# Weight preparation and the first batch's attention in one block, with the expert weights divided in half-width pieces

### Which function is being tuned?

```python
x = L0_attn_x                                   # [4, 1024, 256]
x = _layernorm(x + _L0_attn_ref(x, ...))        # 16 query heads of 16, 4 key heads, rotary, tanh cap, softmax
x = _layernorm(x + _L0_ffn_ref(x, ...))         # weights made ternary from their mean absolute value
x = _layernorm(x + _L1_attn_ref(x, ...))        # scan
x = _layernorm(x + _L1_ffn_ref(x, ...))
x = _layernorm(x + _L2_attn_ref(x, ...))        # retention
x = _layernorm(x + _L2_ffn_ref(x, ...))         # attention; Wa scaled by the roots of w_std and w_rec
x = _layernorm(x + _L3_attn_ref(x, ...))
x = _layernorm(x + _L3_ffn_ref(x, ...))         # 8 experts (w13, w2), top 2, and a shared one
...
def _L0_attn_ref(x, Wq, Wk, Wv, Wo, bo, q_norm_w, k_norm_w):
    ...
    att = jnp.einsum('bhqd,bhkd->bhqk', q, k) / math.sqrt(D)
    att = jnp.where(causal[None, None], att, -jnp.inf)
    att = SOFT_CAP * jnp.tanh(att / SOFT_CAP)
    att = jax.nn.softmax(att, axis=-1)
```

### What was edited?

`setup` and its block are gone. A class `Preparation` yields the same work in steps, woven into the block of the first `Front`. Nine tensors and the tokens are loaded first; the query weights, the first rotary tables and two masks are made from them, and a semaphore (`begun`) then lets the other engines start. Everything else is placed by numbers among the steps of the attention, whose segments stand at 33 + 2.7 x segment. The pieces have up to 1152 columns (15 of them in place of 8), their high parts are made by VectorE, and the piece's subtraction stays on GpSimd.

```diff
-CUT = 2304
+CUT = 1152
         front_consts = (ident, W["identf"], negk)
         with ExitStack() as c, Core(nc) as core:
-            setup(nc, c, core, W, WH, RAW, dram, ident, negq, negk, ones, BIAS, diag, NA, e50, eps, ROPE, scratch)
-        with ExitStack() as c, Core(nc) as core:
             raw, low = raw_and_low(nc, c, "first_xt", [P, KC, T])
             xt_sent = core.sem("first_xt_sent")
+            made = Preparation(nc, c, core, W, WH, RAW, dram, ident, negq, negk, ones, BIAS, diag, NA, e50, eps, ROPE,
+                               scratch)
             front = Front(nc, c, core, "first", raw, low, (xt_sent, 16), (WH["w0qkv"], W["w0qkv"]), Y, front_consts,
                           e50, ROPE[0], lambda s: s)
             with nc.Block() as block:
                 @block.sync
                 def _(sp):
+                    made.load_first(sp)
                     sp.dma_start(raw[:, :, :], dram["xt"][:, :, 0:T]).then_inc(xt_sent, 16)
+                    made.load_rest(sp)
                     for h in range(NCH):
                         at = slice(h * NT // NCH, (h + 1) * NT // NCH)
                         sp.dma_start(X[:, at, :], dram["x"][:, at, :]).then_inc(x_loaded[h], 16)
+                    made.cut_weights(sp)
 
                 @block.tensor
                 def _(pe):
-                    weave(front.tensor(pe))
+                    weave(made.tensor(pe), front.tensor(pe))
 
                 @block.vector
                 def _(dve):
-                    weave(front.vector(dve))
+                    weave(made.first(dve), made.rest(dve), made.high(dve), front.vector(dve))
 
                 @block.scalar
                 def _(act):
-                    weave(front.scalar(act))
+                    weave(made.scalar(act), front.scalar(act))
 
                 @block.gpsimd
                 def _(pool):
-                    weave(front.gpsimd(pool))
+                    weave(made.begin(pool), made.low(pool), front.gpsimd(pool))
...
-def setup(nc, c, core, W, WH, RAW, dram, ident, negq, negk, ones, BIAS, diag, NA, e50, eps, ROPE, scratch):
...
-            for i, piece in enumerate(pieces):
-                w = cut_width(piece)
-                act.wait_ge(cut_loaded[i % 2], 16 * (i // 2 + 1))
-                if i >= 2:
-                    act.wait_ge(cut_stored[i % 2], 32 * (i // 2))
-                nc.scalar.activation(cuts[1][i % 2][:, 0:w], cuts[0][i % 2][:, 0:w], ACT.Copy).then_inc(cut_high, 1)
...
+class Preparation:
+
+
+    FIRST = ("identf", "w0qkv", "qkw0", "cos0", "sin0", "negk", "wstd", "wrec", "alog")
+    HIGH_AT, LOW_AT, EVERY = 40.0, 46.0, 12.0
+
...
+        self.pieces = [(n, k, a, min(a + CUT, w)) for n, w in (("wup", UPW), ("w2", 3 * C)) for k in range(KC)
+                       for a in range(0, w, CUT)]
+        self.pieces += [("wdn", None, a, min(a + CUT // C, NCK)) for a in range(0, NCK, CUT // C)]
+        self.cuts = [[sb(f"cut_{x}{i}", [P, CUT], dt) for i in range(2)] for x, dt in (("r", F32), ("h", FR), ("l", FR))]
...
+        self.early = {n: everything[n] for n in self.FIRST}
+        self.later = {n: t for n, t in everything.items() if n not in self.FIRST}
+        self.all_loaded = 16 * (len(self.later) + 1)
...
+    def load_first(self, sp):
+        for n, t in self.early.items():
+            sp.dma_start(t[tuple(slice(None) for _ in t.shape)], self.dram[n]).then_inc(self.first_loaded, 16)
+
+    def load_rest(self, sp):
+        for n in TERN:
+            sp.dma_start(self.TR[n][:, :, :], self.dram[n]).then_inc(self.tern_loaded, 16)
+        for n, t in self.later.items():
+            sp.dma_start(t[tuple(slice(None) for _ in t.shape)], self.dram[n]).then_inc(self.loaded, 16)
+        sp.dma_start(self.WS[:, :, :], self.dram["wa"]).then_inc(self.loaded, 16)
+
+    def cut_weights(self, sp):
+        pieces, cuts, scratch = self.pieces, self.cuts, self.scratch
+
+        def store(i):
+            w = self.width(pieces[i])
+            sp.wait_ge(self.cut_low, i + 1)
             for x, t in (("h", cuts[1]), ("l", cuts[2])):
+                sp.dma_start(self.place(scratch[f"{pieces[i][0]}_{x}"], pieces[i]),
+                             f32(t[i % 2][:, 0:w])).then_inc(self.cut_stored[i % 2], 16)
+
+        for i, piece in enumerate(pieces):
+            if i >= 2:
+                sp.wait_ge(self.cut_low, i - 1)
+            w = self.width(piece)
+            sp.dma_start(cuts[0][i % 2][:, 0:w], self.place(self.dram[piece[0]], piece)).then_inc(
+                self.cut_loaded[i % 2], 16)
+            if i:
+                store(i - 1)
+            if i == 6:
+                sp.wait_ge(self.tern_cut, len(TERN))
+                for n in TERN:
+                    sp.dma_start(scratch[n], f32(self.TW[n][:, :, :])).then_inc(self.kept, 16)
...
+    def begin(self, eng):
+        yield 6.0
+        eng.wait_ge(self.begun, 1)
+
+    def tensor(self, pe):
+        yield 0.0
+        pe.wait_ge(self.begun, 1)
+        yield 44.0
+        pe.wait_ge(self.red, 1)
+        self.nc.tensor.matmul(self.ps[:, :], self.onesf[:, :], self.A[:, :], start=True, stop=True).then_inc(
+            self.summed, 1)
+
+    def scalar(self, act):
+        yield 6.0
+        act.wait_ge(self.begun, 1)
+        yield 17.5
+        act.wait_ge(self.scales, 1)
+        self.nc.scalar.activation(self.SC[:, 0:2, :], self.SC[:, 0:2, :], ACT.Sqrt).then_inc(self.rooted, 1)
+        yield 40.0
+        self.nc.scalar.activation(self.NA[:, :], self.W["alog"][:, :], ACT.Exp).then_inc(self.al, 1)
+
+    def low(self, pool):
+        for i, piece in enumerate(self.pieces):
+            yield self.LOW_AT + self.EVERY * i
+            w = self.width(piece)
+            pool.wait_ge(self.cut_high, i + 1)
+            self.nc.gpsimd.tensor_tensor(self.cuts[2][i % 2][:, 0:w], self.cuts[0][i % 2][:, 0:w],
+                                         f32(self.cuts[1][i % 2][:, 0:w]), ALU.subtract).then_inc(self.cut_low, 1)
+
+    def high(self, dve):
+        for i, piece in enumerate(self.pieces):
+            yield self.HIGH_AT + self.EVERY * i
+            w = self.width(piece)
+            dve.wait_ge(self.cut_loaded[i % 2], 16 * (i // 2 + 1))
+            if i >= 2:
+                dve.wait_ge(self.cut_stored[i % 2], 32 * (i // 2))
+            high_part(self.nc, self.cuts[1][i % 2][:, 0:w], self.cuts[0][i % 2][:, 0:w]).then_inc(self.cut_high, 1)
+
...
+    def first(self, dve):
+        nc, W, PR, SC = self.nc, self.W, self.PR, self.SC
+        links = Links(dve, self.link)
+        yield 0.0
+        links(nc.vector.memset(self.onesf[:, :], 1.0))
+        links(nc.vector.memset(self.zeros[:, :], 0.0))
+        links(nc.vector.tensor_copy(self.ones[:, :], self.onesf[0:LOW + 1, :]))
+        links(nc.vector.memset(self.e50[:, :], E50))
+        links(nc.vector.memset(self.eps[:, :], LN_EPS))
+        dve.wait_ge(self.first_loaded, 16 * len(self.early))
+        cut_in_two(nc, links, self.WH["w0qkv"][:, :, :], W["w0qkv"][:, :, :], self.RAW["w0qkv"][:, :, :])
+        links(nc.vector.tensor_copy(self.ident[:, :], W["identf"][:, :]))
+        links(nc.vector.tensor_copy(self.negk[:, :], PR["negk"][:, :]))
+        self.turn_tables(links, 0)
+        dve.sem_inc(self.begun, 1)
+        links(nc.vector.tensor_scalar(SC[:, 2, :], PR["wrec"][:, :], 0.1, None, ALU.is_gt))
+        links(nc.vector.tensor_scalar(SC[:, 0, :], PR["wstd"][:, :], 1e-8, None, ALU.max))
+        nc.vector.tensor_scalar(SC[:, 1, :], PR["wrec"][:, :], 1e-8, None, ALU.max).then_inc(self.scales, 1)
+
+    def rest(self, dve):
+        nc, W, PR, SC, A, A2, NW, WS, wa = self.nc, self.W, self.PR, self.SC, self.A, self.A2, self.NW, self.WS, self.wa
+        links = Links(dve, self.rest_link)
+        yield 34.0
+        dve.wait_ge(self.tern_loaded, 16 * len(TERN))
+        w1, w2 = self.TR["w0f1"][:, :, :], self.TR["w0f2"][:, :, :]
+        links(nc.vector.tensor_reduce(A[:, 0:1], w1, AX.XY, ALU.add, apply_absolute_value=True))
+        yield 38.0
+        nc.vector.tensor_reduce(A[:, 1:2], w2, AX.XY, ALU.add, apply_absolute_value=True).then_inc(self.red, 1)
+        yield 50.0
+        dve.wait_ge(self.summed, 1)
+        links(nc.vector.tensor_scalar(A[:, :], self.ps[:, :], 1.0 / (FF * C), 0.7, ALU.mult, ALU.mult))
+        links(nc.vector.tensor_scalar(A2[:, :], A[:, :], -1.0, None, ALU.mult))
+        for j, (n, w) in enumerate(zip(TERN, (w1, w2))):
+            nw = NW[:, :].rearrange("p (a n) -> p a n", a=w.shape[1])
+            yield 54.0 + 15.0 * j
+            links(nc.vector.tensor_scalar(nw, w, A2[:, j:j + 1], None, ALU.is_le))
+            yield 59.0 + 15.0 * j
+            links(nc.vector.tensor_scalar(w, w, A[:, j:j + 1], None, ALU.is_ge))
+            yield 64.0 + 15.0 * j
+            nc.vector.tensor_tensor(self.TW[n][:, :, :], w, nw, ALU.subtract).then_inc(self.tern_cut, 1)
+            dve.wait_ge(self.tern_cut, j + 1)
+        yield 84.0
+        dve.wait_ge(self.loaded, self.all_loaded)
```

(174 more changed lines are left out.)

### What did one profiled run look like?

The page is one execution under the profiler, slowest core; times in us unless marked ns, Lnnn a source line. Parts: engine busy times, 40 slices in busy tenths (PEclk is TensorE's granted clock), DMA queues, the critical chain, the costliest instruction groups (busy, mean ns, idle before and its releaser), DMA issues. The chain is left out here.

```text
span 4251.8 us, 80658 instructions
## 1 busy us (share of the span) xinstructions
PE 3450.7 (81%) x30440; PEld 2509.3 (59%) x30546; DVE 2382.5 (56%) x5530; ACT 1960.0 (46%) x3124; POOL 957.8 (23%) x1688
## 2 busy tenths in 40 slices
PE   0678978697997887869898798887889879786998
PEld 0455755475765565547666575564666557555676
DVE  5326558565444566755554545866454364585656
ACT  1684236443665334634367423553446643264431
POOL 2300114223220203321321011323132102143212
PEclk9898989798998798969899889897999879798899
DMA  8001000100211100010120100001012110001012
GB/s 306 12 21 60 6 1 1 53 2 31 76 33 41 60 6 1 1 52 2 53 71 29 63 26 6 2 13 41 1 68 66 46 60 6 1 2 43 1 53 95
DMA packets 52147, 160.29 MB, mean 38 GB/s; under 512 B 7718, under 2 KB 9128, under 8 KB 47176
## 3 DMA queue, kind: packets, MB, share of 16 engines
q1 hardware_dynamic: 51784, 155.41, 10.2%
HBM read 132.71 MB, written 22.68 MB: 37 GB/s over the span
## 5 line engine op out<-in xcount | busy, mean ns | idle before, releaser
L759 DVE TENSOR_REDUCE a_MX<-a_S 128x1 f32<-128x512 f32 (+2 forms) x864 | 445.8, 551 | 79.5 <-PE a_S L576 61.1
L703 ACT ACTIVATE a_P<-a_S 128x1024 f32<-128x1024 f32 (+1 forms) x360 | 333.8, 939 | 301.5 <-PE a_S L549 301.4
L572 PE MATMUL a_S<-a_KT,a_QT 96*128 96x512 bf16 (+2 forms) x864 | 303.0, 362 | 65.4 <-DVE a_MX L759 55.6
L1303 ACT ACTIVATE next_a_P<-next_bank 128x1024 f32<-128x1024 f32 (+1 forms) x240 | 225.3, 939 | 237.8 <-PE next_bank L1231 196.9
L549 PE MATMUL a_S<-a_QT,a_KT 99*128 99x128 bf16 (+6 forms) x1680 | 291.8, 281 | 3.8 <-ACT a_P L703 2.6
L2653 POOL TENSOR_TENSOR h_hl<-h_g,h_hh 128x512 fp32r<-128x512 f32 (+1 forms) x102 | 131.0, 1285 | 453.3 <-DVE h_hh L119 453.3
L1310 ACT ACTIVATE next_a_P<-next_a_P 128x1024 f32<-128x1024 f32 (+1 forms) x240 | 231.4, 966 | 0.0
L612 PE MATMUL a_O<-a_P,a_Vh 128*32 128x128 f32 (+1 forms) x5184 | 225.2, 276 | 3.6 <-POOL a_P L313 1.2
L313 POOL TENSOR_SCALAR_AFFINE_SELECT a_P<-a_P 128x128 f32<-128x128 f32 (+2 forms) x360 | 126.4, 363 | 377.5 <-ACT a_P L703 357.1
L612 PEld LDWEIGHTS a_O<-a_P,a_Vh 128*32 128x32 f32 (+1 forms) x5184 | 182.0, 118 | 24.0 <-issue 11.4
L1255 PE MATMUL next_bank<-next_a_P,next_a_Vh 128*32 128x128 f32 x3456 | 152.0, 292 | 54.2 <-ACT next_a_P L1310 38.2
(11 more groups left out here) (1145 smaller groups left out, 10002.4 us busy)
## 6 DMA issues: line engine op xcount, KB each, us to landing
h_shares<-gates SPq DMA_DIRECT2D x48, 256.0 KB, 4.4
f3uph<-cut_wup_h SPq DMA_DIRECT2D x12, 768.0 KB, 5.6
f3upl<-cut_wup_l SPq DMA_DIRECT2D x12, 768.0 KB, 7.2
f_w0f<-tern_w0f SPq DMA_DIRECT2D x6, 1024.0 KB, 6.7
f3dnh<-cut_wdn_h SPq DMA_DIRECT2D x15, 384.0 KB, 3.4
f3dnl<-cut_wdn_l SPq DMA_DIRECT2D x15, 384.0 KB, 4.0
X<-in_x SPq DMA_DIRECT2D x8, 512.0 KB, 3.7
out_tokens<-X SPq DMA_DIRECT2D x8, 512.0 KB, 2.6
```

Of the source, the lines that this page charges most:

```text
L572: last = nc.tensor.matmul(dst, QT[0:ROWS, u, 0, qb * P:(qb + 1) * P], KT[0:ROWS, u if kper else 0, 0, a * P:e * P], start=True, stop=(e <= ...
L703: nc.scalar.activation(Pb[(u * NS + s) % NPB][:, 0:w], src[:, 0:w], ACT.Exp, scale=50.0 if cap else scale).then_inc(exp_done, 1)
L759: nc.vector.tensor_reduce(MX[:, qb, (a // 4):(a // 4) + 1], S1[(u * NC + ci) % 2][:, 0:(e - a) * P], AX.X, ALU.max).then_inc(mx_taken, 1)
L1303: nc.scalar.activation(self.Pb[g % self.NPB][:, 0:w], self.Sp[g % 2][:, 0:w], ACT.Tanh, scale=0.25 / 50.0).then_inc(self.tanh_done, 1)
```

### How long did it take before?

| | |
|---|---|
| median of 3 runs | 4235.55 us (4234.55 to 4242.62) |
| profiled execution: time, span | 4253.49 us, 4251.8 us |
| TensorE clock granted, mean | 0.897 |
| busy share of the span: PE, DVE, ACT, POOL | 81%, 56%, 46%, 23% |
| DMA over the span | 160.29 MB, 38 GB/s |

### What happened to the run time?

Change in run time: -2.4%.

| | before | after |
|---|---|---|
| median, first measurement | 4238.31 us (4 runs, 4234.55 to 4242.62) | 4136.68 us (4 runs, 4130.84 to 4142.85) |
| median, a second chip | 4221.09 us (21 runs, 4202.55 to 4246.03) | 4140.26 us (6 runs, 4130.38 to 4145.37) |
| profiled execution: time, span | 4253.49, 4251.8 us | 4133.78, 4132.1 us |
| TensorE clock granted, mean | 0.897 | 0.905 |

The ratio is 0.976 (95% interval 0.9741 to 0.9779) in the first measurement and 0.9806 (0.978 to 0.9832) on the second chip.

What follows compares the result with a forecast made beforehand. The prediction took ScalarE's tanh and exp to bound the attention. Its sum was 4235.5 - 96 (early start) + 16 (late VectorE turns) = 4155.5, given as 4155 us, range 4138 to 4185, with chance 0.96 of faster by over 0.2%.

Steps and rivals of the forecast that it cites:

- The early start: Start of the changed stage: ScalarE begins at about 11 us in place of 107.28, so some 96 us go.
- ScalarE as the bound: Attention: bound by ScalarE's tanh and exp, 132.24 us busy in a stretch of 136; rounding moves to VectorE, about 9 us.
- The price of late VectorE turns: Attention: each head's output must leave PSUM before ScalarE's next scores; late VectorE turns cost 16 us.
- those two engines exclude each other: Attention: VectorE and GpSimd never work together, so old work and preparation hold them 127 of 136 us.
- The forecast's strongest way to slower: VectorE, in order, stands at 13 pieces for about 8 us each: 104 us, 4243.5 in all; slower had chance 0.02.
- The level of the rest: Whole kernel: the sum starts from 4235.5 us before the change, and only the changed stage's terms alter it.

### Why the prediction held in the stage and missed the time

The prediction was 4155 us, 80 less than before, in a range of 4138 to 4185. The first measurement gave 4136.68, just below the range.

**The main cause.** The preparation of the weights, 94 us of VectorE, GpSimd and DMA work in which ScalarE was busy for some 15 us, now runs beside an attention that ScalarE bounds, and so disappears almost whole. ScalarE starts at 10.69 us in place of 107.28; the attention grows by 10.4 us; the stage is 85.7 us shorter. With the same block and the same early start, but the preparation put behind the attention, the kernel took 4217.85 us against 4221.09 of the kernel before: without the overlap there is no measurable gain.

The work that was moved is two jobs. One is the dividing of the expert weights: VectorE rounds a piece, GpSimd subtracts, the DMA loads and stores. The other preparation is VectorE's alone: the ternary weights, the biases, the later tables, `wa`.

**The early start, right.** Forecast: ScalarE at about 11 us, 96 us gone. Measured: 10.69 and 96.59.

**ScalarE as the bound, right.** With the rounding of the pieces given back to ScalarE the stage grew by 12.6 us, about what 14336 columns cost at 2.12 us per 2304 (13.2 us). On VectorE the rounding is beside the path.

**The price of late VectorE turns, too high.** Forecast 16 us, worked out from an occupation of 127 of 136 us as if VectorE and GpSimd never worked together; measured 10.9 (10.4 in the attention, 0.5 ahead of it and behind it). The step that failed here is "those two engines exclude each other", taken for all of VectorE's work. Part of that work is free of it. Timeline of the kernel after, VectorE and GpSimd from 67.70 us:

```profile
67.70 2.64 POOL L2111 TENSOR_TENSOR cut_l<-cut_r,cut_h 128x1152 fp32r<-128x1152 f32 x1 [0.18 <-POOL first_a_Qs L1163]
...
67.76 0.21 DVE L1117 RECIPROCAL first_a_RC<-first_bank 128x8 f32<-128x8 f32 x1 [1.00 <-PE first_bank L1264]
...
68.00 0.29 DVE L1119 TENSOR_TENSOR Y<-first_bank,first_a_RC 128x128 f32<-128x128 f32 x1
...
68.21 3.22 DVE L2172 TENSOR_SCALAR t_w0f_raw<-t_w0f_raw,absum 128x2048 f32<-128x2048 f32 x1
```

The multiplication that reads PSUM (L1119) took 0.29 us beside the subtraction, its time elsewhere too; the operation on SBUF behind it took 3.22 us. With the dividing put behind the attention, and so no subtraction beside it, the same operation took 1.28 us:

```profile
68.74 1.28 DVE L2172 TENSOR_SCALAR t_w0f_raw<-t_w0f_raw,absum 128x2048 f32<-128x2048 f32 x1
```

The Trainium skill states this in "SBUF — State Buffer", section "SBUF: two separate sides": the port pair that VectorE and GpSimd share is an exclusive lock, taken on VectorE's side by its two-port modes or, against a GpSimd operation that reads SBUF, by two SBUF inputs; whichever starts first holds it for the whole instruction, and the other blocks. This trace agrees (0.29 and 3.22 us).

So the attention's turns that read PSUM are not blocked themselves; they are late when work of the preparation stands ahead of them in VectorE's order. In the longest gap of ScalarE, 4.37 us, a blocked operation is part of it: the cast of 128 columns that took 2.26 us in place of 0.23. In the second longest, 2.13 us, nothing is blocked. There an operation of 2.28 us and, at 74.64 us, the rounding of a piece (0.76 us) stand ahead of the take-out of the head's output, both at their usual lengths:

```profile
72.33 2.28 DVE L2174 TENSOR_TENSOR t_w0f<-t_w0f_raw,neg_tern 128x2048 fp32r<-128x2048 f32 x1
...
75.32 0.42 DVE L1107 TENSOR_TENSOR first_a_OT<-first_bank,first_svt 128x256 f32<-128x256 f32 x1
...
77.16 1.02 ACT L1303 ACTIVATE first_a_P<-first_bank 128x1024 f32<-128x1024 f32 x1 [2.13 <-PE first_bank L1231]
```

In sum the gaps need both jobs: against the kernel before, ScalarE idled no longer with the dividing alone among the attention, 2.3 us longer with the other preparation alone, and 9.2 us longer with both. Of the dividing the subtractions count most: with the rounding given back to ScalarE the idle time was still 8.4 us, and VectorE was busy 74.11 us with 159 instructions that it did in 62.72 without the subtractions, so it stood 11.4 us behind GpSimd. How much of the 9.2 us is blocking and how much the mere length of VectorE's queue is not shown: no run has both jobs with the subtractions taken off GpSimd.

The forecast's strongest way to slower, VectorE standing at each piece for its store and load (104 us), did not come: VectorE waited 1.5 us in all for the loads of pieces and less than 0.3 for anything else ahead of a rounding.

**The level of the rest, the step that failed and put the time outside the range.** The sum took the 4235.5 us of three runs as fixed but for the stage. With the measured terms, 96.6 and 10.9, it would have given 4149.8, and the first measurement stood 13 us lower. On a second chip, 21 runs of the kernel before ran from 4202.55 to 4246.03 with a median of 4221.09, while the changed kernel stayed at 4140.26: a difference of 80.8 us. That this is the 80 of the forecast is luck: the stage gave 85.7 us, since the price of late turns was 5 too high, and the time outside it went the other way by about as much. What varies is the time outside the changed stage (profiled spans):

| kernel | stage ends at | outside the stage |
|---|---|---|
| before, profiled execution | 288.92 us | 3962.9 us |
| after, first measurement | 203.25 us | 3928.9 us |
| after, second chip | 203.16 us | 3937.3 us |
| after with 105 us of idle time ahead | 308.09 us | 3932.5 us |
| preparation behind the attention | 281.96 us | 3934.7 us |
| rounding on ScalarE | 215.76 us | 3955.6 us |
| only the dividing among the attention, a third chip | 231.20 us | 3937.6 us |
| only the other preparation among the attention, a third chip | 273.44 us | 3950.6 us |

The work there is the same, and kernels with the change differ by 27 us in it. The profiled execution of the kernel before, 4253.49 us, was longer than all of its 26 timed runs. An estimate from its median on the second chip (a span of 4219.4 us, less the 288.92 of this profile) leaves 3930.5 us outside the stage, no more than with the change. Windows of the four batches of the kernel before (length; busy us of PE, PEld, DVE, ACT, POOL; clock, DMA share, GB/s):

```profile
288.92:1312.84 1023.92, 857.99 (x7606) 625.20 (x7636) 582.68 (x1362) 488.22 (x779) 231.19 (x419) 0.90 0.09 31
1312.84:2347.05 1034.21, 866.32 (x7606) 630.58 (x7636) 582.99 (x1362) 488.42 (x779) 231.19 (x419) 0.89 0.09 31
2347.05:3381.00 1033.95, 865.56 (x7606) 629.43 (x7636) 582.75 (x1362) 488.49 (x779) 231.21 (x419) 0.89 0.09 31
3381.00:4251.80 870.80, 738.01 (x5764) 542.75 (x5764) 525.91 (x1229) 331.34 (x581) 187.91 (x323) 0.89 0.10 34
```

and of the kernel after:

```profile
203.25:1219.60 1016.35, 851.50 (x7606) 619.76 (x7636) 581.96 (x1362) 488.20 (x779) 231.24 (x419) 0.91 0.09 32
1219.60:2253.83 1034.23, 866.72 (x7606) 630.49 (x7636) 582.93 (x1362) 488.34 (x779) 231.23 (x419) 0.89 0.09 31
2253.83:3274.13 1020.30, 852.07 (x7606) 620.14 (x7636) 581.88 (x1362) 488.17 (x779) 231.21 (x419) 0.91 0.09 32
3274.13:4132.10 857.97, 722.49 (x5764) 533.61 (x5764) 525.06 (x1229) 331.01 (x581) 188.01 (x323) 0.92 0.10 35
```

The second batch is equal in both, at a clock of 0.89 (1034.21 and 1034.23 us); where the clock granted is 0.91 or 0.92, a batch is 8 to 14 us shorter, TensorE's busy time shrinks with it, and the other engines' stays. No run shows a cause in the change: a pause of 105 us ahead of the changed kernel, which puts the later stages behind their place in the kernel before, left the time outside the stage about where it was (3932.5 us). Why the first four runs of the kernel before were all at 4234 us or above, as only 3 of the 21 later ones were, stays open. The range left only 17 us below its centre and had nothing in it for this.

### What carries over to other kernels?

A serial preparation can be woven into a stage for little when that stage's bounding engine takes no part in it: keep the added work off the bounding engine, and see which engine's queue the stage depends on for short turns. Where VectorE and GpSimd both get such work, look at what stands ahead of a short turn in the queue: one blocked operation of a few columns delays all behind it. Here nearly all of the gaps were in the first 52 us of the attention, where VectorE was busy for 40 us, and with either job alone they were 0 and 2.3 us; whether spreading the two apart within the stage would remove them was not tried. When a forecast is a difference, set its range by the spread of the unchanged stages, from as many executions as there are, and check a measured surplus against the stage's own rows before explaining it.

### What did the runs show of the hardware?

TensorE pays twice for a wait. Windows of 2 us in the kernel after, around the longest gap:

```profile
94.00:96.00 2.00, 0.18 (x3) 0.00 (x0) 1.97 (x4) 2.00 (x4) 0.94 (x1) 1.00 1.00 298
96.00:98.00 2.00, 0.00 (x0) 0.00 (x0) 1.96 (x2) 0.82 (x1) 1.68 (x1) 0.95 0.33 134
98.00:100.00 2.00, 0.99 (x16) 0.66 (x16) 1.90 (x8) 0.00 (x0) 0.66 (x2) 0.50 0.77 311
100.00:102.00 2.00, 2.00 (x26) 1.20 (x22) 1.61 (x6) 0.80 (x1) 0.72 (x2) 0.50 0.98 302
102.00:104.00 2.00, 2.00 (x22) 1.62 (x22) 1.08 (x3) 1.48 (x3) 0.00 (x0) 0.50 0.71 280
```

After 4.82 us without a matmul the clock granted was 0.50 (1.2 GHz), and the 16 matmuls that ScalarE waited behind took 1.08 us, against 0.64 at the full clock (2.4 GHz):

```profile
75.88 0.64 PE L1255 MATMUL first_bank<-first_a_P,first_a_Vh 128*32 128x128 f32 x16 [3.31 <-DVE first_a_OT L1107]
```

The columns of the windows are length; busy us of PE, PEld, DVE, ACT, POOL; clock, DMA share, GB/s.

VectorE and GpSimd block each other only in some operations. Beside GpSimd's subtraction an operation on SBUF took 3.22 us in place of 1.28 and a cast of 128 columns 2.26 in place of 0.23, while an operation that reads PSUM kept its 0.29 us.

The same kernel on one chip spread over 1% (4202.55 to 4246.03 us in 21 runs), with mean granted clocks from 0.913 in the shortest to 0.900 in the longest.
